# A compacted list in a graph kernel: one-hots of 256 places with computed columns in place of 128 places and a widened payload

**Trace summary.** The page is one execution under the profiler, slowest core; times in us unless marked ns, Lnnn a source line. Parts: engine busy times, 40 slices in busy tenths (PEclk is TensorE's granted clock), DMA queues, the critical chain, the costliest instruction groups (busy, mean ns, idle before and its releaser), DMA issues. The chain is left out here.

```text
span 1141.4 us, 14171 instructions
## 1 busy us (share of the span) xinstructions
PE 505.9 (44%) x2932; PEld 373.0 (33%) x2932; DVE 747.6 (65%) x2838; ACT 475.5 (42%) x1099; POOL 737.6 (65%) x669
## 2 busy tenths in 40 slices
PE   1543364476576766877677462015102675000000
PEld 0433353354454534444444252005102555000000
DVE  6795499877676758545485675667657996589100
ACT  8522563123353235555444521564166553057300
POOL 6787376256565426556656674867587776677775
PEclk9666576566565679899889766558555777555555
DMA  2699964599997024555534484999498996274111
GB/s 64 180 314 300 289 149 111 172 287 305 311 330 259 25 70 157 178 188 201 177 135 157 162 285 113 267 301 333 107 296 286 360 312 220 79 239 158 47 51 35
DMA packets 232022, 228.68 MB, mean 200 GB/s; under 512 B 19281, under 2 KB 213882, under 8 KB 231902
## 3 DMA queue, kind: packets, MB, share of 16 engines
q1 hardware_dynamic: 92766, 102.01, 27.7%
q10 hardware_dynamic: 112512, 80.52, 22.0%
q0 software_dynamic: 26624, 44.81, 15.0%
HBM read 117.11 MB, written 136.50 MB: 222 GB/s over the span
## 5 line engine op out<-in xcount | busy, mean ns | idle before, releaser
L635 POOL DMA_INDIRECT G<-x_in,srci x196 | 223.9, 1142 | 140.3 <-PE segp L1783 79.4
L648 POOL DMA_INDIRECT x_and_z_of_nodes<-area,sum_rows x144 | 147.1, 1021 | 118.2 <-ACT area L818 69.1
L846 ACT ACTIVATE area<-area,AC 128x128 f32<-128x128 f32 x299 | 117.5, 480 | 43.6 <-DVE AC L1564 43.6
L764 ACT ACTIVATE SX<-iota,rel 128x128 f32<-128x128 f32 x196 | 60.3, 391 | 135.1 <-issue 117.7
L818 ACT ACTIVATE area<-hp,zero,inv 128x512 f32<-128x512 f32 x72 | 53.8, 777 | 111.5 <-DMA x_and_z_of_nodes<-area,sum_rows 49.7
L1783 PEld LDWEIGHTS segp<-SX,G 128*128 128x128 f32 x392 | 93.1, 322 | 9.0 <-ACT SX L768 3.6
L665 POOL DMA_INDIRECT G<-part_rows,s0r x70 | 79.7, 1138 | 24.9 <-issue 20.1
L1783 PE MATMUL segp<-SX,G 128*128 128x128 f32 x392 | 92.3, 409 | 3.2 <-ACT SX L768 3.2
L697 POOL DMA_INDIRECT EC<-x_and_z_of_nodes,idx x60 | 64.1, 1068 | 28.3 <-issue 16.8
L1993 PE MATMUL segp<-ZERO 128*128 128x390 f16 (+1 forms) x34 | 15.4, 454 | 144.4 <-DVE EC L1584 141.2
L704 POOL DMA_INDIRECT out_rows<-UT,idx x60 | 59.0, 984 | 18.3 <-issue 17.7
(11 more groups left out here) (466 smaller groups left out, 1524.7 us busy)
## 6 DMA issues: line engine op xcount, KB each, us to landing
x_and_z_of_nodes<-ZERO ACTq DMA_DIRECT2D x28, 1024.0 KB
part_rows<-area SPq DMA_DIRECT2D x36, 768.0 KB, 3.7
area<-x_and_z_of_nodes SPq DMA_DIRECT2D x30, 832.0 KB, 8.7
x_and_z_of_nodes<-x_in ACTq DMA_DIRECT2D x24, 1024.0 KB
area<-x_in SPq DMA_DIRECT2D x23, 832.0 KB, 8.3
out_rows<-area ACTq DMA_DIRECT2D x23, 832.0 KB, 5.4
part_rows<-ZERO SPq DMA_DIRECT2D x14, 768.0 KB
area<-src_low_rows SPq DMA_DIRECT2D x28, 224.0 KB
```

What stands on the lines that cost most here:

```text
L635: g.indirect_dma_start(G[:, slot, 0:D], None, x, bass.IndirectOffsetOnAxis(ap=srci[:, c:c + 1].bitcast(u32), axis=0), bounds_check=last_no ...
L648: g.indirect_dma_start(XZ2, bass.IndirectOffsetOnAxis(ap=sum_rows[:, c:c + 1], axis=0), HS3[:, b, j, 3 * D:4 * D], None, bounds_check=last ...
L764: last = a.activation(FAR[:, j, :], iota[:, 0:P], ACT.Abs, bias=rel[:, c:c + 1], scale=-1.0)
L846: last = a.activation(XLS[b][:, k], XLS[b][:, k], ACT.Identity, bias=shift[:, b, r:r + 1], scale=rs[:, b, r:r + 1])
```

**Old kernel.**

| what | value |
|---|---|
| time, median of 3 | 1147.27 us (1136.95 to 1151.25) |
| the profiled execution | 1143.16 us, span 1141.4 us |
| VectorE busy | 747.6 us (65%) |
| GpSimd busy | 737.6 us (65%) |
| TensorE matmuls busy | 505.9 us (44%) |
| TensorE weight loads busy | 373.0 us (33%) |
| ScalarE busy | 475.5 us (42%) |
| mean granted TensorE clock | 0.674 of full |

**Reference program.**

```python
def _edge_conv(x, src, dst, edge_attr, W, b, denom):
    msg = jnp.concatenate([x[src], edge_attr], axis=1) @ W + b
    s = jax.ops.segment_sum(msg, dst, num_segments=x.shape[0])
    return s / denom[:, None]

counts = segment_sum(ones, dst, num_segments=x.shape[0])
denom = jnp.maximum(counts, 1.0)
h = _edge_conv(x, src, dst, edge_attr, W0, b0, denom)
outputs = [h]
for W, b in ((W1, b1), (W2, b2), (W3, b3)):
    cat = jnp.concatenate(outputs, axis=1)
    outputs.append(_edge_conv(cat, src, dst, edge_attr, W, b, denom))
out = layernorm(x + outputs[-1])          # rows of 128, float32
```

**Modification.** The list gets the form that the edge sums have. VectorE compares the rank within a window of 256 rows that begins at the block of the tile, and does nothing to the payload. TensorE clears the bank, then for each of the seven tiles multiplies the two halves of the one-hot by the six numbers of the payload, into the columns of the tile's block and of the next one. Blocks stand 8 columns apart in the bank, 6 of them used. The block of each tile, relative to the chunk's first, is packed with 3 bits a tile in one word a chunk, which TensorE reads to a register.

```diff
+        lpack = sb("lpack", [P, UNITS], i32)
...
-        SA2 = carve([2, HALF, P], bf16, 2)
-        HOT = carve([2, HALF, HALF + 1], bf16, 2)
-        V32 = carve([2, HALF, HALF + 1, 6], bf16, 2)
+        SA2 = carve([2, HALF, 2 * P], bf16, 2)
...
-            link(v.tensor_copy(list_hi[:, et], list_block[:, et]))
-            link(v.tensor_scalar(wlo[:, et], wlo[:, et], 0.0, None, ALU.max))
-            link(v.tensor_copy(dsti[:, et], wlo[:, et]))
-            link(v.tensor_scalar(previ[:, et], dsti[:, et], 7, None, ALU.logical_shift_right))
-            link(v.tensor_scalar(dsti[:, et], dsti[:, et], 127, None, ALU.bitwise_and))
-            link(v.tensor_copy(shi[:, et], list_hi[:, et]))
-            link(v.tensor_tensor(units(list_hi), units(previ), spread(shi, 0, HALF), ALU.subtract))
+            link(v.tensor_copy(shi[:, et], list_block[:, et]))
+            link(v.tensor_scalar(wlo[:, et], wlo[:, et], 0.0, 1.0, ALU.max, ALU.add))
+            link(v.scalar_tensor_tensor(out=wlo[:, et], in0=shi[:, et], scalar=-float(P), in1=wlo[:, et], op0=ALU.mult, op1=ALU.add))
+            link(v.tensor_tensor(wlo[:, et], wlo[:, et], flag[:, et], ALU.mult))
+            link(v.tensor_scalar(list_hi[:, et], wlo[:, et], -1.0, None, ALU.add))
             v.tensor_scalar(list_block[:, et], shi[:, et], 6.0, None, ALU.mult)
-            link(v.tensor_scalar(wlo[:, et], dsti[:, et], 1.0, None, ALU.add))
-            link(v.tensor_tensor(wlo[:, et], wlo[:, et], flag[:, et], ALU.mult))
-            link(v.tensor_scalar(list_lo[:, et], wlo[:, et], -1.0, None, ALU.add))
+            link(v.tensor_tensor(units(whi), units(shi), spread(shi, 0, HALF), ALU.subtract))
+            acc = wlo[:, 0:UNITS]
+            link(v.tensor_copy(acc, units(whi)[:, :, HALF - 1]))
+            for j in range(HALF - 2, 0, -1):
+                link(v.scalar_tensor_tensor(out=acc, in0=acc, scalar=8.0, in1=units(whi)[:, :, j], op0=ALU.mult, op1=ALU.add))
+            link(v.tensor_scalar(acc, acc, 8.0, None, ALU.mult))
+            link(v.tensor_copy(lpack[:, :], acc))
+            e.sem_inc(s["list_packed"], 1)
...
-                chunk = slice(c * HALF, (c + 1) * HALF)
-                v.tensor_tensor(SA2[:, b, :, :], iotah[:, 0:P].unsqueeze(1).to_broadcast([P, HALF, P]),
-                                list_lo[:, chunk].unsqueeze(2).to_broadcast([P, HALF, P]), ALU.is_equal)
-                link(v.tensor_tensor(HOT[:, b, :, :], iota[:, 0:HALF + 1].unsqueeze(1).to_broadcast([P, HALF, HALF + 1]),
-                                     list_hi[:, chunk].unsqueeze(2).to_broadcast([P, HALF, HALF + 1]), ALU.is_equal))
-                v.tensor_tensor(V32[:, b, :, :, :], V6[:, chunk, :].unsqueeze(2).to_broadcast([P, HALF, HALF + 1, 6]),
-                                HOT[:, b, :, :].unsqueeze(3).to_broadcast([P, HALF, HALF + 1, 6]), ALU.mult).then_inc(s["a_built"], 1)
+                for j in range(HALF):
+                    last = v.tensor_scalar(SA2[:, b, j, :], iotah[:, :], list_hi[:, c * HALF + j:c * HALF + j + 1], None, ALU.is_equal)
+                last.then_inc(s["a_built"], 1)
...
-                to = AC[:, bass.ds(at_, (HALF + 1) * 6)]
-                link(v.tensor_tensor(to, to, HP[c % 2][:, 0:(HALF + 1) * 6], ALU.add))
+                to = AC[:, bass.ds(at_, (HALF + 1) * 6)].rearrange("p (k w) -> p k w", w=6)
+                link(v.tensor_tensor(to, to, HP[c % 2][:, 0:(HALF + 1) * 8].rearrange("p (k w) -> p k w", w=8)[:, :, 0:6], ALU.add))
...
+                if c == 0:
+                    e.wait_ge(s["list_packed"], 1)
+                t.load(ewin, lpack[0:1, c:c + 1])
+                t.matmul(HP[b][:, 0:(HALF + 1) * 8], ZH[:, 0:P], ZH[:, 0:(HALF + 1) * 8], start=True, stop=False)
                 for j in range(HALF):
-                    last = t.matmul(HP[b][:, 0:(HALF + 1) * 6], SA2[:, b, j, :], V32[:, b, j, :, :].rearrange("p k w -> p (k w)"), start=j == 0, stop=j == HALF - 1)
+                    k = block_start(ewin[0], j, 8)
+                    for w in (0, 1):
+                        last = t.matmul(HP[b][:, bass.ds(k + 8 * w, 6)], SA2[:, b, j, w * P:(w + 1) * P], V6[:, c * HALF + j, :],
+                                        start=False, stop=j == HALF - 1 and w == 1)
                 last.then_inc(s["a_mm"], 1)
```

More of the change, by code:

```diff
@@ L355, in gnn_kernel @@
             "e_split e_built e_mm e_added x_summed src_turned src_copied src_stored ec_ready es_hi es_rest es_mid ecs_full et_mm et_copied "
-            "oh_built tab_mm tab_ready os_built look_mm looked a_built a_mm a_added list_ready "
+            "list_packed oh_built tab_mm tab_ready os_built look_mm looked a_built a_mm a_added list_ready "
             "p_mm p_act weights_mm weights_in sc_ready cleared "
```

**Estimate beforehand.** TensorE was to set the pace in the compaction stage: 14 x (16.5 - 12.7) = 53 us, plus about 1 us of arithmetic ahead, on 1147 us gives about 1201; predicted 1200 us, range 1176 to 1232.

**Effect.** New time over old: 1.0501, so slower.

The changed kernel takes 1201.91 us (median of 10 runs, 1197.32 to 1206.73) and the kernel before 1146.57 us (10 runs, 1136.95 to 1151.25). The ratio is 1.0501, 95% interval 1.0467 to 1.0535: slower by 55 us.

The account below looks back on a forecast made before the run.

Parts of the forecast that it names:

- Issue, not width, was the term: List chunk on TensorE: issue of computed columns, not shortened by 6 numbers for 52, raises it from about 0.6 to 3.0 us.
- Matmuls ahead in the queue: TensorE in the compaction stage: a chunk right behind an x unit hides some of its issue; no separate size given.
- TensorE would set the pace, and VectorE's saving would be hidden: Compaction stage: a pair takes 16.5 us on TensorE against 12.7 before, hiding VectorE's 6 us saving.
- The saving of about 0.2 us a chunk: VectorE's list build: seven comparisons at 1.46 us replace 1.67 us, 6 us over the stage if VectorE alone set the pace.
- the gaps between the chunks: TensorE, between parts of a pair: only some of four register reads shows, taking the pair from 15.9 to 16.5 us.
- For the stage the prediction took 53 us: The 28 compaction rounds: 14 pairs, each going from 12.7 to 16.5 us, add 53 us.
- The 1 us put down for the longer arithmetic ahead of the stage: Ahead of the compaction stage: longer arithmetic adds about 1 us.
- The reads of the word: Each list chunk on TensorE reads a register; a VectorE read that left 0.66 us was the measure, partly showing.
- The strongest counter-argument: TensorE computes columns ahead in x matmuls and waits, VectorE stays the limit and saves 6 us: 1141 us; within 2%, chance 0.09.

**Why the prediction was right in time and cause, and where a step missed.**

The forecast was 1200 us, slower, because TensorE would have to compute a column for each tile of the list. The measured time is 1201.9 us against 1146.6 before. A chunk is seven tiles of 128 edges, an x unit is TensorE's sums of x for seven tiles, and a pair is one x unit with two chunks of the edges and two of the list.

**The main cause.** The list's matmuls now take columns from register arithmetic that stands between the matmuls on TensorE's own instruction stream. Fourteen narrow matmuls a chunk added to the old kernel at constant columns left the time at 1143.7 us (ratio 0.9998). The same fourteen with a read of the packed word and with columns computed for each tile took 1204.2 us (1.0515). With the same read, but the columns computed once a chunk and kept in registers, they took 1150.2 us (1.0059). So neither the count of the matmuls nor a register as an address makes the loss; the arithmetic does, 54 us of the 60.5 us between constant and computed columns. The other 6.5 us are an upper bound for the read and the arithmetic once a chunk in that kernel.

**Issue, not width, was the term.** The prediction read the edge chunk, 3.05 us for fourteen matmuls of 52 columns, as issue, and put the list at about 3.0 us for 6 columns. The loads of a list chunk, with its clearing matmul, took 2.94 and 2.86 us, and with the idle gap behind them 3.43 and 3.35 us. Inside, the pitch of a tile is 0.46 us: 0.23 us of loads and 0.22 us of idle time, the same for 6 columns as for 52. At constant columns fourteen loads and matmuls took 0.45 us in all, 0.03 us each, at a granted clock of 1.00 of full in that microsecond. The Trainium skill, TensorE: Matmul & The Clock Gate, section "Back-to-back issue gap", states about 60 cycles, a floor of some 25 ns, for matmuls of 1 to 64 columns. The 0.03 us at constant columns lie close to that floor, and the kernel after is far from it.

**Matmuls ahead in the queue hide only a part of it.** Behind an x unit, whose f32 matmuls keep TensorE busy, the edge chunk's first eight loads follow one another in 0.47 us without a gap. Behind a chunk with computed columns, gaps of 0.16 to 0.30 us open after the first one to four loads and then after every tile. The Trainium skill, Advanced Engine Details and Errata, section "Sequencer Loop", states that the sequencer pushes an engine instruction into a queue and executes a control instruction itself, and that other engine instructions can be read and queued meanwhile. The eight loads without a gap agree with a queue that was filled while x matmuls ran; that reading was not tested by a run. The seven wide list matmuls of the kernel before, at constant columns, did not hide the arithmetic of the edge chunk behind them either: that chunk's loads took 3.05 us before and 2.98 us after.

**TensorE would set the pace, and VectorE's saving would be hidden.** That held. VectorE's waits for TensorE's edge and list matmuls came to 38.0 and 51.7 us from 225 to 430 us, where before it had waited 1.3 us for the edges' and 3.0 us for the list's. With the list's comparisons made twice, 36 us more work for VectorE, the time was 1202.7 us. The saving of about 0.2 us a chunk could not show.

**The step that was too small: the gaps between the chunks.** The prediction took 16.5 us for a pair on TensorE: 3.8 for the x unit, 12.1 for the four chunks, and about 0.6 for reads of the packed words that would show. One stretch of the trace has 17.2 us: 3.4 for the x unit, 10.9 for the four chunks, and 2.9 us of idle gaps between the parts. Over the stage these gaps are 33.6 us in about 12 pairs (17.0 ahead of the list chunks, 9.3 ahead of the edge chunks, 7.3 ahead of the x units), 2.8 us a pair. So the gaps were priced at about a fifth of what they were, and the x unit and the chunks 1.6 us too high; the two misses partly cancel, which is luck. For the stage the prediction took 53 us. The list's loads span 232.0 us for 171.5: 60.5 us, 4.3 us a pair for the 3.8 forecast. The median of the runs rose by 55 us only, since the profiled execution of before, 1143.2 us, is 3 us below its median and that of after, 1205.1 us, is 3 us above. So the total came out closer to the forecast than the stage did, and that too is chance. The 1 us put down for the longer arithmetic ahead of the stage is 0.8 us in the trace (the list's first load starts at 222.8 us for 222.0).

**The reads of the word.** The prediction took a read on VectorE, 0.66 us of idle time ahead of an add, as the measure of a read on TensorE. A gap of 0.92 to 0.98 us stood ahead of the list's matmuls. With both words read at once ahead of the edge chunk, the gap went and another, 1.23 us for 0.48, opened at the next edge chunk. The kernel took 1200.3 us, ratio 1.0466 (1.0410 to 1.0523) beside 1.0501 (1.0467 to 1.0535) for the change. The stage was 6 us shorter in the trace, and the time was not. How much of a gap is the read and how much is arithmetic, and what a single read costs at the end of the kernel, stays open.

**The strongest counter-argument failed.** It was that TensorE's sequencer would compute ahead in its waits and during x matmuls, so that the time would be 1141 us. Fourteen matmuls at constant columns did fit into the waits. The computed columns did not: for a list chunk they need 2.9 us, and the waits for VectorE that could take them were 22.5 us in 165 us.

**What to carry to other kernels.**

Price a matmul whose address is computed by the register instructions in front of it, not by its columns: here a tile with two matmuls at computed columns costs 0.46 us on TensorE, at 6 columns as at 52. With constant columns or with registers computed beforehand it is 0.03 to 0.04 us a matmul. Moving a one-hot from VectorE into computed columns can pay where TensorE has that much slack in that stage. Long matmuls ahead may hide a part of the cost, as they seem to for the first eight loads behind an x unit. Before swapping such work, see in the waits which of the two engines waits for the other; here TensorE waited 22.5 us for VectorE, against some 73 us of new issue (an estimate: 28 list chunks whose loads take 2.9 us for 0.3).

Look in the trace for what an added instruction left there: the read added beside the constant columns, whose word nothing used, left no record, so that kernel could not price the read.

**What the runs showed of the hardware that was not expected.**

- Fourteen weight loads with their matmuls of 6 columns, and one clearing matmul, added to each of 28 chunks in a stage that two engines share, changed the time by nothing measurable (0.9998, 0.9964 to 1.0033).
- A register as a matmul's address is nearly free by itself: fourteen such matmuls took 0.55 us where constant ones took 0.45 us.
- In the kernels with the added matmuls, the recorded register instructions of a tile's matmuls, two of 46 ns and one of 32 ns, add up to 0.12 us and stand for an idle time of 0.22 to 0.27 us ahead of the next pair of loads. The kernel whose columns are computed for each tile has 336 and 168 of them at its added matmuls, the one with columns computed once 56 and 28.
- The read of the list's word to a TensorE register took 0.30 to 1.00 us, median 0.61; a read of two at once had a median of 0.53 us.
